# Reordering VectorE's work inside a group of seven products in a fast matrix multiplication

**Profile.** One profiled execution on the slowest core, in us unless ns is written; L12 is line 12 of the kernel. 1 busy time (PEld: TensorE's weight loads), 2 busy tenths in 40 slices (PEclk: granted clock), 3 DMA queues, 4 the chain that ended last, 5 costly groups with the idle time before them and its releaser, 6 DMA issues.

```text
span 2692.1 us, 32968 instructions; the slowest of 8 cores (2673.5 to 2692.1 us)
## 1 busy us (share of the span) xinstructions
PE 2524.5 (94%) x12128; PEld 1143.5 (42%) x12368; DVE 1230.0 (46%) x1763; ACT 511.5 (19%) x777; POOL 208.6 (8%) x389
## 2 busy tenths in 40 slices
PE   6999999999999988999998999999999989999985
PEld 2444444444444433444443444444444434444432
DVE  2564565343443434444445663444344344444447
ACT  3233323211111111111111221111111111111111
POOL 2000000100000000000000001000000000000000
PEclk9999999999999999999999999999999999999998
DMA  9433554735455484554476476445554845545762
GB/s 153 80 65 62 103 126 71 121 52 114 86 115 118 96 193 94 117 115 95 104 173 140 107 130 109 71 87 110 118 105 97 188 111 117 115 90 109 161 152 71
DMA packets 118300, 298.76 MB, mean 111 GB/s; under 512 B 8704, under 2 KB 47744, under 8 KB 117632
## 3 DMA queue, kind: packets, MB, share of 16 engines
q0 software_dynamic: 63504, 205.55, 44.0%
q1 hardware_dynamic: 54640, 91.10, 10.4%
HBM read 458.09 MB, written 44.04 MB: 187 GB/s over the span
## 4 chain that ended last, share of the span: by engine, by line
PE 78%; DMA 13%; issue 3%; DVE 2%; SPq 2%; ACT 1%; POOL 0%; DVEq 0%; ACTq 0%; POOLq 0%
PE PS L666 51%; PE PS L539 16%; DMA PB<-h2p 6%; DMA PB<-h1p 4%; PE PS L503 3%; PE PS L520 2%; SPq L394 2%; PE PS L511 2%; DMA R<-x1d 2%; PE PS L614 1%; DVE TMPA L882 1%; DMA R<-wT 1%; PE PS L580 1%; PE PS L577 1%; DMA spd<-R 1%
## 5 line engine op out<-in xcount | busy, mean ns | idle before, releaser
L666 PE MATMUL PS<-R,PB 128*128 128x512 bf16 x5595 | 1246.5, 381 | 48.5 <-DVE TMPA L882 37.6
L666 PEld LDWEIGHTS PS<-R,PB 128*128 128x128 bf16 x5712 | 559.3, 98 | 726.9 <-issue 64.2
L666 PE MATMUL PS<-R 128*128 128x512 bf16 x1053 | 246.1, 389 | 41.4 <-DVE TMPA L882 40.2
L666 PE MATMUL PS<-X1T,PB 128*128 128x512 bf16 x1115 | 251.8, 381 | 7.9 <-DVE TMPA L882 6.8
L539 PE MATMUL PS<-X1T,PB 128*128 128x512 bf16 x1001 | 221.5, 379 | 2.4 <-DVE R L764 0.8
L539 PE MATMUL PS<-PB 128*128 128x512 bf16 x1004 | 220.3, 379 | 1.1
L1158 ACT ACTIVATE TP<-TMPA,CFS 128x512 bf16<-128x512 f32 x128 | 92.3, 722 | 497.0 <-DVE TMPA L882 432.9
L666 PEld LDWEIGHTS PS<-R 128*128 128x128 bf16 x1072 | 105.3, 100 | 178.1 <-issue 62.7
L789 DVE TENSOR_TENSOR PB<-PB 128x2048 bf16<-128x2048 bf16 x52 | 63.7, 1225 | 240.5 <-DMA PB<-h2p 111.9
L666 PEld LDWEIGHTS PS<-X1T,PB 128*128 128x128 bf16 x1136 | 111.0, 98 | 143.5 <-issue 12.4
L874 DVE TENSOR_TENSOR TMPA<-PS,TMPA 128x512 f32<-128x512 f32 x72 | 49.7, 691 | 253.9 <-PE PS L666 253.9
(11 more groups left out here) (146 smaller groups left out, 1879.7 us busy)
## 6 DMA issues: line engine op xcount, KB each, us to landing
PB<-h2p POOLq DMA_DIRECT2D x96, 512.0 KB, 10.8
PB<-h1p POOLq DMA_DIRECT2D x92, 512.0 KB, 10.7
PB<-w POOLq DMA_DIRECT2D x64, 512.0 KB, 6.2
spd<-R SPq DMA_DIRECT2D x60, 512.0 KB, 8.6
R<-spd SPq DMA_DIRECT2D x14, 1920.0 KB, 30.2
R<-h1p POOLq DMA_DIRECT2D x36, 512.0 KB, 8.6
R<-h2p POOLq DMA_DIRECT2D x32, 512.0 KB, 8.3
PB<-w3p POOLq DMA_DIRECT2D x24, 512.0 KB, 10.2
```

The source lines that it names most:

```text
L666: mm = t.matmul(bank, unit(u, c * 128, 128), opnd(kind, tb, o, c), start=(c == 0 and k < 3), stop=(c == 15), skip_group_check=True)
```

**Timings so far.**

| | before |
|---|---|
| time, median of 3 | 2709.45 us (2703.07 to 2796.8) |
| profiled execution: its time, span of its slowest core | 2694.2 us, 2692.1 us |
| TensorE (PE) busy | 2524.5 us, 94% |
| VectorE (DVE) busy | 1230.0 us, 46% |
| ScalarE (ACT) busy | 511.5 us, 19% |
| matmuls of the products, L666 | 5595 + 1053 + 1115 + 139 recorded, 379 ns each |
| one 128 x 2048 sum or difference on VectorE, L789 | 1225 ns |
| a load of one 512 KB weight block, h2p | 10.8 us from issue to landing |
| mean granted TensorE clock | 0.977 to 0.982 |

**Task.**

```python
def _tlin(x, w, s):
    return jnp.einsum('bsi,oi->bso', x, w) * s
...
x = _layernorm(x + attn(x, ...))                         # x: (8, 2048, 1024)
h = silu(_tlin(x, w1_w, w1_s)) * _tlin(x, w2_w, w2_s)    # 1024 -> 4096
h = gelu(_tlin(h, h1_w, h1_s), approximate=False)        # 4096 -> 4096
h = gelu(_tlin(h, h2_w, h2_s), approximate=False)        # 4096 -> 4096
x = _layernorm(x + _tlin(h, w3_w, w3_s))                 # 4096 -> 1024
```

**Change tried.** Inside a group VectorE's instructions stand in another order. The two differences of a group are made at the head of that group, no longer at the end of the one before. CB comes ahead of the sum S5 for the next group, and the second EB ahead of S2 and S1. The counts of `v_s` and `v_c` keep their order, and what each instruction waits for is as before. The differences of the first group are still made ahead of it.

```diff
@@ combos(tb, g) @@
                 nxt = g + 1 < NG
+                if g > 0:
+                    differences(tb, g)
                 if g > 0 and GROUPS[g - 1][0] != "w3":
                     operand_sums(tb, g - 1)
                 if kind == "w3" and m > 0:
@@
                 v.wait_ge(p_pr, NP * G + 2)
                 v.wait_ge(s_c, 2 * G + 1)
                 v.tensor_tensor(EB, W, EB, ALU.add).then_inc(v_c, 1)
-                if nxt:
-                    sum_s5(tb, g + 1)
-                    sum_s2(tb, g + 1)
                 v.wait_ge(p_pr, NP * G + 4)
                 v.wait_ge(v_c, 5 * G + 1)
@@
                 if nxt:
-                    sum_s1(tb, g + 1)
+                    sum_s5(tb, g + 1)
                 v.wait_ge(p_pr, NP * G + 5)
                 v.tensor_tensor(EB, EB, W, ALU.subtract).then_inc(v_c, 1)
@@
                 if nxt:
-                    differences(tb, g + 1)
+                    sum_s2(tb, g + 1)
+                    sum_s1(tb, g + 1)
                 if kind != "w3" and m == 15:
                     t1_sums(tb, g)
                 v.wait_ge(p_pr, NP * G + 6)
```

**Estimate beforehand.** The prediction took TensorE to bound the stretch, stopped chiefly by waits for CB. From 2706 us it took off 88 us, 80 from those waits and 8 from the clock, giving 2618 us, range 2588 to 2652.

**After the run.** Run time went down by 1.5%.

| | before | after |
|---|---|---|
| time, median | 2706.26 us of 4 | 2735.84 us of 4 (2660.76 to 2822.33) |
| executions that are compared, three each | 2695.58 to 2709.45 us | 2659.97 to 2662.95 us |
| ratio to the kernel before | | 0.9847, 95% interval 0.9805 to 0.9888 |
| spans of the 8 cores in the profile, mean | 2682.8 us | 2653.0 us |
| mean granted TensorE clock | 0.977 to 0.982 | 0.979 to 0.982 |

In two of the executions after (2808.72 and 2822.33 us) one die ran slower at a lower granted clock, which lifts their median; such executions are left out of the ratios and of every time given from here on. The change saves 1.5%, and the mean span of the cores fell by 29.8 us, where 88 us had been forecast.

The account below looks back on a forecast made before the run.

Parts of the forecast that it names:

- of 86.8 us I expect 80 back: TensorE's waits for CB before the sixth product, 86.8 us in 39 stops: running CB ahead of the sums returns 80 us.
- a late sum S5 now holds back only the combination for the seventh product: In the worst stop, S5 ending at 1009.1 us would still precede the seventh product, so its lateness stays hidden.
- the two differences at the head of a group cost nothing on the path: Two differences of 1.22 us each ahead of the first combination: about 10 us available, some 6 used, none on the path.
- the clock would add 8 us: TensorE's granted clock, 0.72 around the worst stop, would rise with fewer stops, giving an estimated 8 us over all stops.
- The prediction's own counter-case: Blocks arrive later, late sums hold the last two combinations, GELUs and next group's head: about 2680 us; within 2%, chance 0.08.

**Why the prediction was wrong.**

The prediction gave 2618 us, from 2588 to 2652, as likeliest; the kernel took 2659.97 to 2662.95 us, a ratio of 0.9847 (0.9805 to 0.9888) to the kernel before. A gain of over 2%, given a chance of 0.90, did not come.

Some names for what follows. The layers h1, h2 and w3 are done in 36 groups for each of two token blocks, and a group is seven products on TensorE. CB is the second of a group's combinations on VectorE (L882 before, L881 after), and the sixth product waits for it; EB is the third (L892 before, L891 after), and the seventh product waits for it. L666 are the matmuls of the products, L781 the weight sum S5 for the next group, L789 the sum S2. At the end of h1 and of h2 SyncE reloads operand tiles of the next layer from the buffer spd in DRAM; h1p, h2p and w3p are the weights, which GpSimd loads in blocks of 512 KB.

**The main cause.** The change removes the late combination wherever that alone held TensorE: the 62 ordinary groups fell from 1536.4 to 1498.8 us in all, the mean of the cores, which is full speed. But more than half of the stops stood at the four layer ends (the last group of h1 or h2 with the first group of the next layer), where the kernel reloads 7.86 MB of operand tiles from DRAM beside the weight blocks, and there the time is set by how long that traffic takes. Those four ends took 263.3 us before and 270.3 us after, against 193.4 us at full speed. With the reload cut to one row of 15 they took 193.7 us in the new order and 196.4 us in the old. With 8 rows they took 219.4 us in the new order. So the reload holds the ends, and VectorE's order hardly does. Whether its bytes or its number of 1 KB packets count, no run tells: a cut in rows lowers both.

**The step that failed: "of 86.8 us I expect 80 back".** It is the size of this term that failed: in ordinary groups 37.6 us came back, and at the layer ends nothing. The prediction took the total of a wait as a sum of like stops. They were of two kinds, as the timeline of TensorE before shows, on its slowest core:

```profile
1043.22 7.07 PE L666 MATMUL PS<-R 128*128 128x512 bf16 x32 [1.16 <-DVE TMPA L882]
...
1068.63 7.07 PE L666 MATMUL PS<-R,PB 128*128 128x512 bf16 x31 [1.08 <-DVE TMPA L882]
```

These are two of the short ones, 0.3 to 2.2 us each, all in ordinary groups. The kernel before with its reload cut to one row kept 38.6 us of stops on CB, 34 of them, the longest 2.8 us. The long ones, eight stops at the four layer ends that come to 53 us of the 86.8, 3.1 to 9.95 us each, were the same shortage of DMA seen through a late weight block. Taking the combination out of the late weight block's way left the reload itself to wait for.

**The reason stands in the rows of the DMA queues.** For 48 us from the start of the reload at the end of h1, before (from 972 us) and after (from 954 us), the lines are, for the kernel before,

```profile
DMA packets 8498, 10.58 MB, mean 220 GB/s; under 512 B 159, under 2 KB 7839, under 8 KB 8497
q1 hardware_dynamic: 7744, 7.86, 55.9%
q0 software_dynamic: 753, 2.70, 29.9%
```

and for the kernel after

```profile
DMA packets 8482, 10.51 MB, mean 219 GB/s; under 512 B 159, under 2 KB 7839, under 8 KB 8481
q1 hardware_dynamic: 7744, 7.86, 56.6%
q0 software_dynamic: 737, 2.63, 32.2%
```

The first line is packets, bytes and rate, the next two the queue of the reload and that of the weight blocks with packets, MB and the share of the 16 DMA engines. Both kernels move nearly the same bytes in the same 48 us at 219 to 220 GB/s, with the two queues taking 86 to 89% of all 16 engines between them. Of the transfers issued in them a weight block took 17 to 18 us to land before and 18 to 21 us after (medians), against 10.8 and 12.0 us for h2p over the whole kernel. From the issue of the first transfer of a reload to the landing of its last it took 44.4 to 46.9 us before and 46.3 to 49.4 us after, at the four layer ends of the slowest core; with one row of 15 it took 5.6 to 9.8 us. The Trainium skill says (page "DMA: Bandwidth & Descriptors", section "Issuing engines are not separate DMA queues") that transfers started by different engines run on the same 16 DMA engines and interleave. By that, the reload, issued by SyncE, and the weight blocks, issued by GpSimd, share these engines, and the trace agrees: the two shares above nearly fill them. With the reload cut to one row in the old order, VectorE's longest wait for a weight block ahead of S5 fell from 11.5 to 5.0 us.

**The sign was readable before.** The prediction read the slowest core alone. On core 0 of the kernel before, the end of h1 in the first token block already stopped for the reload, not for CB, as its timeline shows:

```profile
993.67 9.54 PE L666 MATMUL PS<-R,PB 128*128 128x512 bf16 x31 [9.72 <-DMA R<-spd]
```

That layer end took 63.0 us there, and 66.5 us on the slowest core, which stopped 9.36 us for CB. Stops of nearly the same length for two different causes, on two cores of one execution, suggest that both waits have one bound behind them; the runs with the cut reload showed it.

**That a late sum S5 now holds back only the combination for the seventh product was right, and not enough.** The prediction followed one stop of 9.36 us on CB and had it vanish. It did vanish, but in the same group TensorE stopped 12.01, 0.89 and 1.54 us for the reload instead. The step asked which other result of VectorE would come late, and not which transfer would.

**That the two differences at the head of a group cost nothing on the path was nearly right.** They stand ahead of the operand sums, whose last store the reload waits for, and the first reload was issued 10.2 us after ScalarE's copy of Y in the last group of a layer, against 9.0 us before (means of all layer ends and cores). With the operand sums put back in front of them it was 9.2 us, the ratio was 0.9861 (0.9836 to 0.9885), no different, and the four layer ends were 1.7 us shorter in all.

**A cost that was not forecast: the ends into w3.** They grew by 4.3 and 4.7 us. There VectorE scales and adds a residual row right behind CB, and that row waits for its load from x1d, which SyncE issues behind the reloads. Before, CB itself came late and hid most of the wait, of which 8.0 us were left against 55.3 us after. After, VectorE stands still behind an early CB, and the sum S5 and the second EB stand behind it, as the timeline of VectorE after shows on core 5:

```profile
2520.42 0.69 DVE L881 TENSOR_TENSOR TMPA<-TMPA,PS 128x512 f32<-128x512 f32 x1 [6.21 <-PE PS L666]
2546.51 0.75 DVE L841 SCALAR_TENSOR_TENSOR R<-TMPA,CFS,R 128x512 f32<-128x512 f32 x1 [25.40 <-DMA R<-x1d]
2547.18 1.22 DVE L781 TENSOR_TENSOR PB<-PB 128x2048 bf16<-128x2048 bf16 x1
2548.31 0.68 DVE L891 TENSOR_TENSOR TMPA<-TMPA,PS 128x512 f32<-128x512 f32 x1
```

With that load issued ahead of the reloads, the ends into w3 were 3.7 and 4.6 us shorter on four cores. The ratio to the kernel before, 0.9846 (0.9828 to 0.9864), didn't show it, but the mean span of all 8 cores was 2643.3 to 2645.7 us in three executions against 2652.1 to 2653.0 us without this move. So it gave back some 8 us of a core's span; what that is worth in the ratio stays open.

**That the clock would add 8 us was wrong.** The mean granted clock was 0.977 to 0.982 before and 0.979 to 0.982 after. The clock is lost after long stops, and the long stops stayed: in the kernel after, stretches of 11, 3 and 3 us in and behind a stop of 12.01 us for the reload show 0.60, 0.50 and 0.68 in the column behind the two busy times:

```profile
979.00:990.00 11.00, 0.00 (x0) 0.00 (x0) 0.60 0.91 225
990.00:993.00 3.00, 2.60 (x7) 0.98 (x8) 0.50 0.49 145
993.00:996.00 3.00, 3.00 (x11) 1.07 (x9) 0.68 1.01 310
```

With the reload cut to one row, the mean clock was 0.989 to 0.992 in the new order and 0.990 to 0.993 in the old, so the short stops made no difference to it.

**The sum, as it came out**, on the mean of the cores: 37.6 us back in ordinary groups, 7.0 us given away at the layer ends, nothing from the clock beyond that; 30.6 us, beside 29.8 us in the spans. Moving CB alone ahead of the sums gave 29.3 of the 37.6 us; moving S2 and S1 behind EB and the differences to the head of the group gave the rest, and no run tells these two apart. The prediction's own counter-case, that most stops come back under another name and the kernel takes about 2680 us, was nearer to the measured 2661 us than the forecast, with another mechanism (late sums and GELUs), and at 0.08 for an end within 2% it was given too little weight.

**What to carry to other kernels.**

A total of waits is worth reading stop by stop: the many short ones and the few long ones can have different causes, and only those whose last wait is the reordered one come back. Before taking a stop as gain, ask what else would have been missing at that moment, and look at a second core of the same execution, where the other of two late things may come last. Where the DMA engines are near full, as at these layer ends, a different order of the compute engines moved the wait from one transfer to the next; a smaller reload shortened the stretch, and so did issuing the small transfer that is needed first ahead of the large ones.

**What the runs showed of the hardware.**

- During a reload of 7.86 MB in 1 KB rows beside 2.6 to 2.7 MB of weight blocks, a core's DMA engines moved 219 to 220 GB/s in all at 86 to 89% of their time, with all 8 cores at work. Cutting the reload from 15 rows to 8 and to 1 shortened the ends into h2 from 64.2 us (the mean of the two) to 52.0 and 48.4 us.
- In the kernel after, TensorE ran stretches of 220 and 300 us without a stop at a granted clock of 1.00, the upper of its two levels, 2.4 GHz, with all 8 cores at work. A stop of 1.16 us left it at 1.00 in the 10 us around it; in the first 3 us behind stops of 9.36 and 12.01 us it was 0.50, that is 1.2 GHz, and behind the second of these the sixteen matmuls of the next product took 5.82 us instead of 3.6 us.
